# Accumulating the last W_o products in PSUM onto partial sums carried there by identity products

## The chip, the cores and the metric

The kernel runs on all 8 cores of one Trainium2 chip. Each core computes its own share of the output and nothing is exchanged between cores. The metric is the device time in microseconds of the slowest core. The profile is one execution, shown for the slowest of its cores (core 1); every core runs the same program on its own data.

## The reference, cut to what matters

The model has two batches of 2048 tokens of width 256, in fp32:

```python
x = x + attn_a(layernorm(x))     # linear attention, 16 heads of 64, no softmax
x = x + ffn(layernorm(x))        # x @ weight.T + pooled(x) @ disha
x = x + attn_b(layernorm(x))     # causal softmax attention, 16 heads of 16, rotary, biases, W_o
x = x + ffn(layernorm(x))
```

The last two lines decide the end of the kernel: a core takes the weighted values of its own tokens ("the context"), adds the value bias, multiplies by W_o (`wo_w`), adds `wo_b` and the residual x, and then applies the normalised ffn: `y = x3 + (x3 @ weff) * rs`, where `weff` is the ffn weight with the pooled part and the mean folded in and `rs` is one over the deviation of the row.

## The kernel before, in words

A core owns 512 tokens of one batch, as every fourth token of its 2048 tokens. It first computes layers one to three for all 2048 tokens, since it needs keys and values of all of them. After that come 96 attention steps (8 blocks of 4 heads x 256 own tokens; a step is one block of 128 keys): TensorE computes scores (L1090), ScalarE the exponentials (L652), GpSimd zeroes the future keys in steps on the diagonal (L452), and TensorE weighs the values (L1106), two steps behind the scores. Between steps the maxima of later blocks, and what closes an earlier block, are placed by a table (`CLOSING`, `maxima_plan`). All engines run lists of instructions in the order in which the code issues them, and semaphores say when one may begin.

The 512 own tokens are two halves of 256 (two tiles of 128 each). The first half is finished beside the attention steps of the second. For the second half, the context of heads 0 to 7 (chunk 0 of the contraction) is also multiplied by W_o beside the steps: `("wo", 1)` adds it to `xo` (L812), which then holds residual + bias + the chunk-0 part, token by token. `("turn", 1)` transposes `xo` and leaves it in `x3T` (L818), feature by feature. So there are two partial sums, `xo` (tokens on partitions) and `x3T` (features on partitions), and both still lack the product of chunk 1, whose last block of heads is only ready after step 96.

What comes after the last step is a single line of work: DVE copies the weighted values out (L900), TensorE turns them back (L1048), DVE divides by the sums (L796, L799), TensorE transposes the context (L936), ScalarE adds the bias (L659), TensorE multiplies by W_o, once per token tile (L954, two products of 256 columns into banks 2 and 3) and once feature by feature (L1262, two products of 256 columns into bank 4). DVE adds the first two to `xo` (L918) and the other to `x3T` (L924), takes the statistics of `xo` (L920, L926, aggregated at L674), ScalarE takes the root (L476), DVE its reciprocal (L680), TensorE multiplies `x3T` by `weff` (L954, four products), and DVE forms y (L910). SyncE stores each tile as it is ready (L367). Three times in this line TensorE issues four transposes of the identity matrix into bank 1 (`idle_turns`, L1246) whose result nobody reads.

Of the kernel before, what the change touches and what calls it, by code (L numbers as in the profile page):

```python
# [17 lines left out]
ACT = mybir.ActivationFunctionType  # L18
# [3 lines left out]
B, S, D = 2, 2048, 256  # L22
CORES = 8
SHARE = CORES // B
P = 128
KC = D // P
TILES = S // P
GT = 4
# [42 lines left out]
QB = OWN // HALVES  # L71
# [8 lines left out]
PV_LAG = 2  # L80
BACK_LAG = PV_LAG + 2
ROOM = 0
IDLE_TURNS = 4
CLOSING = {("ctx", 0): -7, ("wo", 0): -4, ("turn", 0): -3, ("ffn", 0): 1, ("ctx", 1): 4, ("wo", 1): 6, ("turn", 1): 8}

FIRST_TILE = {FIRST_STEP[-1] - 6: ("wo", 0), FIRST_STEP[-1] - 1: ("ffn", 0)}
# [65 lines left out]
MAX_INDEX = {t: m for m, t in enumerate(MAX_ORDER)}  # L152
# [8 lines left out]
def core_program(nc, ctx, io, out):  # L161
# [3 lines left out]
    def sem(name):  # L165
        return ctx.enter_context(nc.semaphore(name))
# [6 lines left out]
    wq, wk, wv, wo = (wqkvo[:, :, i, :] for i in range(4))  # L173
    weff = sb("weff", [P, KC, D])
# [6 lines left out]
    ident = sb("ident", [P, P])  # L181
    ident_b = sb("ident_b", [P, P], BF16)
    eps = sb("eps", [P, 1])
    st = sb("st", [P, len(LN) + 1, GT, 6])
# [47 lines left out]
    ctxT = xT3[:, 0, :, :]  # L232
    x3T = xT3[:, 1, :, :]
# [14 lines left out]

    TP, TB, KB, MB = 0, 2, 4, 6
    OV = KB  # L250
    T1B = (TB, MB)

    def ring_bank(m):
# [4 lines left out]
    def ring_wait(m):  # L258
# [24 lines left out]
    mx_ok, mx_done, nm_ok, high_ok, m_first, m_in = (  # L283
        sem(n) for n in ("mx_ok", "mx_done", "nm_ok", "high_ok", "m_first", "m_in"))
    sc_ok, p_ok, hid_ok, pv_ok, o_done, rec_ok = (sem(n) for n in ("sc_ok", "p_ok", "hid_ok", "pv_ok", "o_done", "rec_ok"))
    own_bias, c_tr, c_sb, wo_ok, x3_ok, ff_ok, y_ok, stored = (
        sem(n) for n in ("own_bias", "c_tr", "c_sb", "wo_ok", "x3_ok", "ff_ok", "y_ok", "stored"))


    OUT = [16 * (K_PARTS.count(p) + Q_PARTS.count(p)) for p in range(3)]  # L290
# [2 lines left out]
    CLOSE = len(LN)  # L293
# [178 lines left out]
    def _(act):  # L472
        def deviation(e, tiles=slice(0, GT), count=None):

            act.wait_ge(var_ok, (e if count is None else count) + 1)
            act.activation(sd[:, e, tiles], mv[:, e, tiles, 1], ACT.Sqrt, bias=eps[:, 0:1]).then_inc(sd_ok, 1)  # L476
# [180 lines left out]
        deviation(CLOSE, slice(0, 2), CLOSE)  # L657
        act.wait_ge(c_tr, 1)
        act.activation(ctxT[:, KC - 1, QB:], ps[:, 0, QB:], ACT.Identity, bias=biases[:, 2, KC - 1:KC]).then_inc(c_sb, 1)  # L659
        deviation(CLOSE, slice(2, 4), CLOSE + 1)  # L660


    @block.vector
    def _(dve):
# [232 lines left out]
        last = len(BLOCKS) - 1  # L897
# [5 lines left out]
        def finish(half, product_of):  # L903
            tiles = slice(2 * half, 2 * half + 2)
            scale_of(CLOSE, tiles, CLOSE + half)
            dve.wait_ge(rs_ok, CLOSE + half + 1)
            for t, j in enumerate((2 * half, 2 * half + 1)):
                if half == 1:
                    dve.wait_ge(ff_ok, t + 1)
                dve.scalar_tensor_tensor(xo[:, j, :], product_of(t), rs[:, CLOSE, j:j + 1], xo[:, j, :],  # L910
                                         ALU.mult, ALU.add).then_inc(y_ok, 1)
# [3 lines left out]

        for t in range(2):
            dve.wait_ge(wo_ok, t + 1)
            dve.tensor_tensor(xo[:, 2 + t, :], ps[:, TB + t, t * D:(t + 1) * D], xo[:, 2 + t, :], ALU.add).then_inc(x3_ok, 1)  # L918
        dve.wait_ge(x3_ok, 2)
        dve.bn_stats(st[:, CLOSE, 2, :], xo[:, 2, :]).then_inc(stats, 1)  # L920
        dve.wait_ge(wo_ok, 3)
        for t in range(2):
            to = x3T[:, :, QB + t * P:QB + (t + 1) * P]
            dve.tensor_tensor(to, ps[:, OV, :].rearrange("p (c t) -> p c t", c=KC)[:, :, t * P:(t + 1) * P], to,  # L924
                              ALU.add).then_inc(x3_ok, 1)
        dve.bn_stats(st[:, CLOSE, 3, :], xo[:, 3, :]).then_inc(stats, 1)  # L926
        aggregate(CLOSE, range(2, 4), CLOSE * GT + 2)
        finish(1, lambda t: ps[:, MB + t, t * D:(t + 1) * D])


    @block.tensor
    def _(pe):
# [18 lines left out]
        def token_major(j, bank, lhsT, w, chunks=range(KC)):  # L951

            for c in chunks:
                last = pe.matmul(ps[:, bank, (j % 2) * D:(j % 2 + 1) * D], lhsT[:, c, j * P:(j + 1) * P], w[:, c, :],  # L954
                                 start=(c == chunks[0]), stop=(c == chunks[-1]))
            return last
# [263 lines left out]
        for s, (n, kb) in enumerate(STEPS):  # L1220
# [20 lines left out]
                bank_of_maxima(item)  # L1241
            if s + 1 in FIRST_TILE:
                first_tile(FIRST_TILE[s + 1])
        def idle_turns():
            for _ in range(IDLE_TURNS):
                pe.transpose(ps[:, 1, 0:P], ident[:, :], ident[:, :])  # L1246

        for s in range(len(STEPS) - PV_LAG, len(STEPS)):
            weigh(s)
        idle_turns()  # L1250
        bank_of_maxima(("back", len(BLOCKS) - 1))
        idle_turns()


        pe.wait_ge(mx_done, len(MAX_ORDER))
        transposes(0, 1, lambda j: vals[:, j, :], range(KC - 1, KC)).then_inc(c_tr, 1)
        idle_turns()
        pe.wait_ge(c_sb, 1)
        for t in range(2):
            token_major(2 + t, TB + t, ctxT, wo, range(KC - 1, KC)).then_inc(wo_ok, 1)  # L1260
        for c in range(KC):
            last = pe.matmul(ps[:, OV, c * QB:(c + 1) * QB], wo[:, KC - 1, c * P:(c + 1) * P], ctxT[:, KC - 1, QB:],  # L1262
                             start=True, stop=True)
        last.then_inc(wo_ok, 1)
        for t in range(2):
            pe.wait_ge(x3_ok, 3 + t)
            token_major(2 + t, MB + t, x3T, weff).then_inc(ff_ok, 1)


# [64 lines left out]
```

## Time and profile before

| | |
|---|---|
| time, median of 3 runs | 257.64 us (255.98, 257.67, 257.64) |
| time of the profiled execution | 256.83 us |
| its span on the slowest core (first to last instruction) | 254.9 us |
| spans of the 8 cores | 253.2 to 254.9 us |
| TensorE matmul busy | 233.1 us, 91% |
| VectorE (DVE) busy | 168.9 us, 66% |
| ScalarE (ACT) busy | 133.4 us, 52% |
| GpSimd (POOL) busy | 79.0 us, 31% |

The shares are averages over stages. For the last ten microseconds the views that tell are the chain of waits, read in order of time, and the timeline. In the timeline an fp32 product shows as two MATMUL records (x4 is two products), a transpose as one. Records overlap: a record's length is longer than the distance to the next one. Time outside the span (256.83 - 254.9 = 1.9 us) is launch and end.

### The profile page before, as it was taken

The numbers are of one execution on the slowest core, as the hardware profiler recorded it, in microseconds if no ns is written. First come the engines' busy times: TensorE is split into PE (matmuls) and PEld (weight loads), VectorE is DVE, ScalarE is ACT, GpSimd is POOL, SyncE is SP. The second block draws the span as 40 slices with busy tenths as digits, with TensorE's granted clock in tenths as the row PEclk, the third lists the DMA queues.
The fourth block names the chain that finished last, engine by engine and source line by source line (L and its number), as shares of the span: only waits on it lengthen the run. The fifth ranks groups of instructions, "written<-read, shape, count | busy, mean of one in ns | idle before, by whom it ended". The sixth has DMA issues, their size and how long they took to land.

```text
span 254.9 us, 6641 instructions; the slowest of 8 cores (253.2 to 254.9 us)
## 1 busy us (share of the span) xinstructions
PE 233.1 (91%) x2573; PEld 156.0 (61%) x2573; DVE 168.9 (66%) x434; ACT 133.4 (52%) x219; POOL 79.0 (31%) x104
## 2 busy tenths in 40 slices
PE   0899999999899999888898989999999999899985
PEld 0798488888758586434454545665555555566553
DVE  1651240788717999756899799979889879232235
ACT  2685130032583566633636443676676675458750
POOL 4002000000015184983999632471221212112210
PEclk9999999999999999999999799999999999999999
DMA  6999970000000625801732532300000000000002
GB/s 155 264 335 271 293 284 13 21 0 3 1 0 0 182 78 134 227 3 39 191 85 69 146 105 20 89 3 3 3 3 3 3 3 3 1 3 1 4 3 82
DMA packets 21121, 19.89 MB, mean 78 GB/s; under 512 B 8034, under 2 KB 20066, under 8 KB 20962
## 3 DMA queue, kind: packets, MB, share of 16 engines
q1 hardware_dynamic: 21054, 19.45, 27.3%
q8 instruction: 22, 0.36, 0.6%
q14 instruction: 9, 0.07, 0.1%
q10 hardware_dynamic: 36, 0.00, 0.0%
HBM read 10.37 MB, written 0.52 MB: 43 GB/s over the span
## 4 chain that ended last, share of the span: by engine, by line
PE 57%; DVE 16%; POOL 10%; issue 8%; ACT 5%; DMA 2%; SPq 1%; POOLq 0%; DVEq 0%; ACTq 0%
PE ps L954 11%; PE ps L1090 10%; PE ps L1106 9%; PE ps L1034 7%; PE ps L1116 5%; DVE pm L783 5%; PE ps L936 3%; PE ps L1169 3%; PE ps L1130 3%; POOL region_p L424 2%; POOL region_p L405 2%; POOL region_p L415 2%; POOL hml L434 2%; DMA x<-in_x 2%; ACT hml L533 2%
## 5 line engine op out<-in xcount | busy, mean ns | idle before, releaser
L652 ACT ACTIVATE region_p<-ps 128x1024 f32<-128x1024 f32 (+3 forms) x96 | 69.2, 772 | 43.9 <-PE ps L1090 43.8
L783 DVE TENSOR_REDUCE pm<-ps 128x1 f32<-128x512 f32 (+3 forms) x128 | 76.2, 634 | 13.7 <-PE ps L1034 8.3
L1034 PE MATMUL ps<-region_k,qst 96*32 96x512 bf16 (+3 forms) x640 | 49.2, 355 | 5.7 <-DVE pm L783 4.2
L452 POOL TENSOR_TENSOR region_p<-region_p,seen 128x128 int32<-128x128 int32 x64 | 28.6, 457 | 74.7 <-ACT region_p L652 74.7
L1106 PE MATMUL ps<-region_p,vu 128*17 128x256 f32 (+7 forms) x768 | 39.0, 322 | 0.5 <-ACT region_p L652 0.4
L1090 PE MATMUL ps<-qst,region_k 98*128 98x256 bf16 (+7 forms) x384 | 38.9, 244 | 0.6 <-ACT region_p L652 0.4
L1090 PEld LDWEIGHTS ps<-qst,region_k 98*128 98x128 bf16 x384 | 30.0, 98 | 12.6 <-ACT region_p L652 4.9
L1106 PEld LDWEIGHTS ps<-region_p,vu 128*17 128x17 f32 x768 | 20.1, 97 | 16.6 <-ACT region_p L652 1.8
L1034 PEld LDWEIGHTS ps<-region_k,qst 96*32 96x32 bf16 x640 | 14.2, 95 | 23.7 <-DVE pm L783 11.8
L405 POOL TENSOR_TENSOR region_p<-region_p,region_r 128x1024 f32<-128x1024 f32 x4 | 9.5, 2370 | 43.8 <-ACT region_p L517 43.8
L954 PE MATMUL ps<-wqkvo,region_t 128*128 128x256 f32 x80 | 20.2, 391 | 0.5 <-DVE region_t L808 0.4
L1116 PE MATMUL ps<-region_k 128*128 128x256 f32 (+1 forms) x64 | 13.7, 377 | 7.2 <-ACT region_k L559 7.2
L483 ACT ACTIVATE region_p<-ps 128x512 f32<-128x512 f32 x16 | 8.6, 587 | 17.9 <-PE ps L936 17.9
L780 DVE CUSTOM_DVE_ANT_0 ps<-ps,masks 128x128 f32<-128x128 f32 (+3 forms) x32 | 15.7, 491 | 2.2 <-PE ps L1034 1.9
L1116 PEld LDWEIGHTS ps<-region_k 128*128 128x128 f32 x64 | 11.9, 226 | 8.5 <-issue 7.2
L954 PEld LDWEIGHTS ps<-wqkvo,region_t 128*128 128x128 f32 x80 | 14.2, 190 | 3.4 <-issue 0.9
L1007 PE MATMUL ps<-region_t,wqkvo 128*128 128x512 f32 x32 | 14.8, 599 | 0.0
L954 PE MATMUL ps<-weff,region_p 128*128 128x256 f32 x64 | 14.5, 380 | 0.0
L954 PE MATMUL ps<-m_sb,region_p 128*128 128x256 f32 x60 | 13.4, 379 | 0.0
L954 PEld LDWEIGHTS ps<-weff,region_p 128*128 128x128 f32 x64 | 11.9, 190 | 1.9 <-issue 0.4
L954 PEld LDWEIGHTS ps<-m_sb,region_p 128*128 128x128 f32 x60 | 11.3, 190 | 1.5
L434 POOL TENSOR_TENSOR hml<-region_p,hml 128x1280 bf16<-128x1280 f32 x4 | 11.5, 2868 | 1.9 <-ACT hml L540 1.9
(129 smaller groups left out, 286.8 us busy)
## 6 DMA issues: line engine op xcount, KB each, us to landing
region_k<-hml SPq DMA_DIRECT2D x24, 256.0 KB, 3.2
region_r<-in_rope SPq DMA_DIRECT2D x1, 2048.0 KB, 15.5
x<-in_x SPq DMA_DIRECT2D x3, 512.0 KB, 9.7
qst<-hml SPq DMA_DIRECT2D x24, 64.0 KB, 2.8
region_k<-in_wvT_a SPq DMA_DIRECT2D x1, 1024.0 KB, 14.9
region_k<-in_wkT_a SPq DMA_DIRECT2D x1, 1024.0 KB, 16.5
region_k<-in_woT_a SPq DMA_DIRECT2D x1, 1024.0 KB, 19.7
region_k<-in_wq_a SPq DMA_DIRECT2D x4, 256.0 KB, 8.8
```

Of the source, the lines that this page charges most:

```text
L405: pool.tensor_tensor(kc[g % 2][:, :, 0:GTOK], kf[:, :, 0:GTOK], rope[:, 0:1, cols].to_broadcast([P, KC, GTOK]), ALU.mult).then_inc(cos_ok, 1)
L434: pool.tensor_tensor(hml[:, 2, :, :], kc[g % 2], hml[:, 1, :, :], ALU.subtract).then_inc(low_ok, 1)
L452: pool.tensor_tensor(tile, tile, seen[:, :].unsqueeze(1).to_broadcast([P, HG, OT]), ALU.mult).then_inc(hid_ok, 1)
L652: act.activation(prob[:, s % SLOTS_P, :, off:], ps[:, bank:bank + 2, :].rearrange("p b (h t) -> p (b h) t", t=QB)[:, :, off:], ACT.Exp, sc ...
L780: dve.tensor_tensor_reduce(bank[:, 0:keys], bank[:, 0:keys], mask_q[:, GTOK - keys:], 1.0, 3 * NEG, ALU.add, ALU.max, to).then_inc(mx_done, 1)
L783: dve.tensor_reduce(to, bank[:, 0:keys], AX.X, ALU.max).then_inc(mx_done, 1)
L954: last = pe.matmul(ps[:, bank, (j % 2) * D:(j % 2 + 1) * D], lhsT[:, c, j * P:(j + 1) * P], w[:, c, :], start=(c == chunks[0]), stop=(c == ...
L1007: last = pe.matmul(ps[:, bank, :], wk[:, c, n * P:(n + 1) * P], xt[:, c, :], start=(c == 0), stop=(c == KC - 1))
L1034: last = pe.matmul(ps[h * COLS:(h + 1) * COLS, bank, 0:keys], qst[0:KROWS, u * HG + h, (j * GT + a) * OT:(j * GT + a + 1) * OT], kst[0:KRO ...
L1090: last = pe.matmul(to[:, off:], kst[:, u * HG + h, kb * P:(kb + 1) * P], qst[:, u * HG + h, half * QB + off:(half + 1) * QB], start=True, ...
L1106: last = pe.matmul(ps[h * COLS:h * COLS + VW, OV, off:QB], vu[:, kb, u * HG + h, :], prob[:, s % SLOTS_P, h, off:], start=(kb == 0), stop= ...
L1116: last = pe.matmul(ps[:, KB + c, c * P:D], tile[:, c * P:(c + 1) * P], tile[:, c * P:D], start=(g == 0 and j == 0), stop=(g == GROUPS - 1 ...
```

## The change

The identity transposes are gone. In their place TensorE multiplies the partial sums by the identity matrix, which puts them into PSUM: `x3T` tile by tile into banks 7 and 1 (`carry_turned`), `xo` tile by tile into banks 2 and 3 (`carry`). The last W_o products then accumulate there. The feature-by-feature products come first and are cut by token tile: four of 128 columns instead of two of 256. ScalarE copies the sums out of PSUM into `x3T` (new line 663) and `xo` (new line 667), in place of DVE's four additions. DVE takes the statistics straight from PSUM.

```diff
 def core_program:
+    TURNED = (MB + 1, 1)
+    FFN = (MB, MB - 1)
 ...
     @block.scalar
         act.wait_ge(c_tr, 1)
         act.activation(ctxT[:, KC - 1, QB:], ps[:, 0, QB:], ACT.Identity, bias=biases[:, 2, KC - 1:KC]).then_inc(c_sb, 1)
+        for t in range(2):
+            act.wait_ge(turned_ok, t + 1)
+            act.activation(x3T[:, :, QB + t * P:QB + (t + 1) * P], ps[:, TURNED[t], 0:QB].rearrange("p (c n) -> p c n", c=KC),
+                           ACT.Copy).then_inc(x3_ok, 1)
+        for t in range(2):
+            act.wait_ge(stats, CLOSE * GT + 3 + t)
+            act.activation(xo[:, 2 + t, :], ps[:, TB + t, t * D:(t + 1) * D], ACT.Copy).then_inc(x3_ok, 1)
         deviation(CLOSE, slice(2, 4), CLOSE + 1)
 ...
     @block.vector
                 if half == 1:
+                    dve.wait_ge(x3_ok, 3 + t)
                     dve.wait_ge(ff_ok, t + 1)
 ...
         for t in range(2):
             dve.wait_ge(wo_ok, t + 1)
-            dve.tensor_tensor(xo[:, 2 + t, :], ps[:, TB + t, t * D:(t + 1) * D], xo[:, 2 + t, :], ALU.add).then_inc(x3_ok, 1)
-        dve.wait_ge(x3_ok, 2)
-        dve.bn_stats(st[:, CLOSE, 2, :], xo[:, 2, :]).then_inc(stats, 1)
-        dve.wait_ge(wo_ok, 3)
-        for t in range(2):
-            to = x3T[:, :, QB + t * P:QB + (t + 1) * P]
-            dve.tensor_tensor(to, ps[:, OV, :].rearrange("p (c t) -> p c t", c=KC)[:, :, t * P:(t + 1) * P], to,
-                              ALU.add).then_inc(x3_ok, 1)
-        dve.bn_stats(st[:, CLOSE, 3, :], xo[:, 3, :]).then_inc(stats, 1)
+            dve.bn_stats(st[:, CLOSE, 2 + t, :], ps[:, TB + t, t * D:(t + 1) * D]).then_inc(stats, 1)
         aggregate(CLOSE, range(2, 4), CLOSE * GT + 2)
 ...
     @block.tensor
-        def idle_turns():
-            for _ in range(IDLE_TURNS):
-                pe.transpose(ps[:, 1, 0:P], ident[:, :], ident[:, :])
-
+        def carry_turned(t):
+            for c in range(KC):
+                pe.matmul(ps[:, TURNED[t], c * P:(c + 1) * P], ident[:, :], x3T[:, c, QB + t * P:QB + (t + 1) * P],
+                          start=(c == 0), stop=False)
+
+        def carry(t):
+            pe.matmul(ps[:, TB + t, t * D:(t + 1) * D], ident[:, :], xo[:, 2 + t, :], start=True, stop=False)
+
+        pe.wait_ge(mx_done, MAX_INDEX["turn", 1] + 1)
+        carry_turned(0)
         for s in range(len(STEPS) - PV_LAG, len(STEPS)):
             weigh(s)
-        idle_turns()
+        carry_turned(1)
         bank_of_maxima(("back", len(BLOCKS) - 1))
-        idle_turns()
+        carry(0)
         pe.wait_ge(mx_done, len(MAX_ORDER))
         transposes(0, 1, lambda j: vals[:, j, :], range(KC - 1, KC)).then_inc(c_tr, 1)
-        idle_turns()
+        carry(1)
         pe.wait_ge(c_sb, 1)
         for t in range(2):
-            token_major(2 + t, TB + t, ctxT, wo, range(KC - 1, KC)).then_inc(wo_ok, 1)
-        for c in range(KC):
-            last = pe.matmul(ps[:, OV, c * QB:(c + 1) * QB], wo[:, KC - 1, c * P:(c + 1) * P], ctxT[:, KC - 1, QB:],
-                             start=True, stop=True)
-        last.then_inc(wo_ok, 1)
+            for c in range(KC):
+                last = pe.matmul(ps[:, TURNED[t], c * P:(c + 1) * P], wo[:, KC - 1, c * P:(c + 1) * P],
+                                 ctxT[:, KC - 1, QB + t * P:QB + (t + 1) * P], start=False, stop=(c == KC - 1))
+            last.then_inc(turned_ok, 1)
         for t in range(2):
-            pe.wait_ge(x3_ok, 3 + t)
-            token_major(2 + t, MB + t, x3T, weff).then_inc(ff_ok, 1)
+            last = pe.matmul(ps[:, TB + t, t * D:(t + 1) * D], ctxT[:, KC - 1, QB + t * P:QB + (t + 1) * P], wo[:, KC - 1, :],
+                             start=False, stop=True)
+            last.then_inc(wo_ok, 1)
+        for t in range(2):
+            pe.wait_ge(x3_ok, 1 + t)
+            token_major(2 + t, FFN[t], x3T, weff).then_inc(ff_ok, 1)
```

The instructions of TensorE from the last weighing of values (L1106) to the end of the program, before. `region_r` holds `xo`, the values and the copied-out sums; `region_t` holds the context `ctxT` and `x3T`; `wqkvo` holds W_o. A row counts instructions of the code, each of which is two records where it is an fp32 product.

```order
L1106 MATMUL ps<-region_p,vu 17x32 x3
L1246 MATMUL ps<-ident 128x128 x4
L1048 MATMUL ps<-ident,region_r 128x128 [waits o_done,mx_done]
L1048 MATMUL ps<-ident,region_r 128x128
L1246 MATMUL ps<-ident 128x128 x4
L936 MATMUL ps<-ident,region_r 128x128 [waits mx_done]
L936 MATMUL ps<-ident,region_r 128x128
L1246 MATMUL ps<-ident 128x128 x4
L954 MATMUL ps<-wqkvo,region_t 128x256 [waits c_sb]
L954 MATMUL ps<-wqkvo,region_t 128x256
L1262 MATMUL ps<-region_t,wqkvo 128x256 x2
L954 MATMUL ps<-weff,region_t 128x256 [waits x3_ok]
```

The same place after (line numbers are those of the changed program: L1107 is L1106 of before, L1049 is L1048, L937 is L936, L955 is L954):

```order
L1107 MATMUL ps<-region_p,vu 17x32 x3
L1248 MATMUL ps<-region_t,ident 128x128 x2
L1049 MATMUL ps<-ident,region_r 128x128 [waits o_done,mx_done]
L1049 MATMUL ps<-ident,region_r 128x128
L1253 MATMUL ps<-region_r,ident 128x256
L937 MATMUL ps<-ident,region_r 128x128 [waits mx_done]
L937 MATMUL ps<-ident,region_r 128x128
L1253 MATMUL ps<-region_r,ident 128x256
L1270 MATMUL ps<-region_t,wqkvo 128x128 [waits c_sb]
L1270 MATMUL ps<-region_t,wqkvo 128x128 x3
L1274 MATMUL ps<-wqkvo,region_t 128x256 x2
L955 MATMUL ps<-weff,region_t 128x256 [waits x3_ok]
```

Each group of four transposes has become two products of 128 columns or one of 256, and the feature-by-feature products (L1270) now stand ahead of the token-by-token ones (L1274). Two more identity products of 128 columns stand ahead of the last two steps of weighing, behind a wait for `("turn", 1)`.

The last instructions of ScalarE, after (before, the three ACTIVATE rows that stay, L477 twice and L660, stood alone, as L476 and L659):

```order
L477 ACT_TABLE_LOAD
L477 ACTIVATE sd<-mv,eps 128x2 [waits var_ok]
L660 ACTIVATE region_t<-ps,biases 128x256 [waits c_tr]
L663 ACTIVATE region_t<-ps 128x2x128 [waits turned_ok] x2
L667 ACTIVATE region_r<-ps 128x256 [waits stats] x2
L477 ACTIVATE sd<-mv,eps 128x2 [waits var_ok]
```

The root of the second half's deviation now stands behind four copies. No second table load comes with them.

## Rows read from the trace of the kernel before

**Rows 1.** Cores view: span and mean granted clock of two cores.

```profile
core 1: 254.9 us, clock 0.993
core 4: 253.2 us, clock 1.000
```

**Rows 2.** Chain of waits, core 1, from 244 us: start us, length us, what.

```profile
245.10 0.59 PE ps L1246 x4
...
245.73 0.42 PE ps L1048 x2
...
247.24 0.48 ACT region_t L659
...
247.77 0.71 PE ps L954 x2
...
248.51 0.42 DVE region_r L918
...
249.40 0.43 DVE st L920
249.83 0.41 DVE region_t L924
...
250.28 2.01 PE ps L954 x8
```

**Rows 3.** Timeline, core 1, 236 to 256 us: start, length, instruction, [idle before <-releaser].

```profile
238.16 0.69 DVE L818 COPY region_t<-ps 128x512 f32<-128x512 f32 x1 [1.40 <-PE ps L936]
...
244.06 0.62 PE L1106 MATMUL ps<-region_p,vu 128*17 128x256 f32 x8 [0.35 <-ACT region_p L652]
...
244.85 0.25 PE L1106 MATMUL ps<-region_p,vu 128*17 128x32 f32 x8 [0.17 <-POOL region_p L452]
...
245.16 0.43 DVE L900 COPY region_r<-ps 128x256 f32<-128x256 f32 x1 [6.31 <-PE ps L1106]
...
247.04 0.60 PE L1246 MATMUL ps<-ident 128*128 128x128 f32 x4
...
250.47 0.42 DVE L926 BATCH_NORM_STATS2 st<-region_r 128x6 f32<-128x256 f32 x1
250.93 0.25 DVE L674 BATCH_NORM_AGGREGATE mv<-st 128x2 f32<-128x6 f32 x2
251.21 0.29 ACT L476 ACTIVATE sd<-mv,eps 128x2 f32<-128x2 f32 x1 [3.49 <-DVE mv L674]
251.54 0.17 DVE L680 RECIPROCAL rs<-sd 128x2 f32<-128x2 f32 x1 [0.36 <-ACT sd L476]
251.74 1.06 DVE L910 SCALAR_TENSOR_TENSOR region_r<-ps,rs,region_r 128x256 f32<-128x256 f32 x2
```

**Rows 4.** Timeline of TensorE, 97.56 to 135 us: unbroken products of 128 and 256 columns.

```profile
98.85 1.05 PE L1013 MATMUL ps<-region_t,wqkvo 128*128 128x128 f32 x8
...
121.82 1.99 PE L954 MATMUL ps<-wqkvo,region_t 128*128 128x256 f32 x8
```

**Rows 5.** Source lines 1013 and 954: record lengths, ns min/median/max.

```profile
L1013 PE MATMUL ps<-region_t,wqkvo x32: 273/275/377, 73.7 to 116.7; 128*128 128x128 f32 x32
L954 PE MATMUL ps<-wqkvo,region_t x4: 379/379/483, 247.8 to 248.5; 128*128 128x256 f32 x4
```

**Rows 6.** Groups by line and shape, ScalarE: busy us, mean ns of one.

```profile
L633 ACT ACTIVATE region_r<-ps 128x256 f32<-128x256 f32 x7 | 2.7, 387 | 0.3 <-PE ps L1106 0.3
```

**Rows 7.** Groups by line and shape, VectorE, PSUM and SBUF input.

```profile
L910 DVE SCALAR_TENSOR_TENSOR region_r<-ps,rs,region_r 128x256 f32<-128x256 f32 x2 | 1.0, 484 | 0.1
L910 DVE SCALAR_TENSOR_TENSOR region_r<-xn,rs,region_r 128x256 f32<-128x256 f32 x2 | 0.9, 482 | 0.0
```

**Rows 8.** Table of stretches, core 1: busy by engine, PEclk, DMA share, GB/s.

```profile
138.50:142.00 3.50, 2.46 (x45) 1.23 (x37) 3.34 (x9) 2.43 (x4) 2.95 (x4) 1.00 0.83 219
142.00:145.40 3.40, 3.40 (x34) 2.11 (x34) 2.53 (x8) 0.30 (x2) 2.37 (x3) 0.50 0.32 87
...
244.00:248.00 4.00, 3.42 (x33) 2.22 (x34) 1.88 (x6) 2.23 (x5) 0.45 (x1) 1.00 0.02 4
```

More of the change, by code:

```diff
@@ L82 @@
 ROOM = 0
-IDLE_TURNS = 4
 CLOSING = {("ctx", 0): -7, ("wo", 0): -4, ("turn", 0): -3, ("ffn", 0): 1, ("ctx", 1): 4, ("wo", 1): 6, ("turn", 1): 8}
@@ L285, in core_program @@
     sc_ok, p_ok, hid_ok, pv_ok, o_done, rec_ok = (sem(n) for n in ("sc_ok", "p_ok", "hid_ok", "pv_ok", "o_done", "rec_ok"))
-    own_bias, c_tr, c_sb, wo_ok, x3_ok, ff_ok, y_ok, stored = (
-        sem(n) for n in ("own_bias", "c_tr", "c_sb", "wo_ok", "x3_ok", "ff_ok", "y_ok", "stored"))
+    own_bias, c_tr, c_sb, wo_ok, turned_ok, x3_ok, ff_ok, y_ok, stored = (
+        sem(n) for n in ("own_bias", "c_tr", "c_sb", "wo_ok", "turned_ok", "x3_ok", "ff_ok", "y_ok", "stored"))
     OUT = [16 * (K_PARTS.count(p) + Q_PARTS.count(p)) for p in range(3)]
@@ L917, in _ @@
             dve.wait_ge(wo_ok, t + 1)
-            dve.tensor_tensor(xo[:, 2 + t, :], ps[:, TB + t, t * D:(t + 1) * D], xo[:, 2 + t, :], ALU.add).then_inc(x3_ok, 1)
-        dve.wait_ge(x3_ok, 2)
-        dve.bn_stats(st[:, CLOSE, 2, :], xo[:, 2, :]).then_inc(stats, 1)
-        dve.wait_ge(wo_ok, 3)
-        for t in range(2):
-            to = x3T[:, :, QB + t * P:QB + (t + 1) * P]
-            dve.tensor_tensor(to, ps[:, OV, :].rearrange("p (c t) -> p c t", c=KC)[:, :, t * P:(t + 1) * P], to,
-                              ALU.add).then_inc(x3_ok, 1)
-        dve.bn_stats(st[:, CLOSE, 3, :], xo[:, 3, :]).then_inc(stats, 1)
+            dve.bn_stats(st[:, CLOSE, 2 + t, :], ps[:, TB + t, t * D:(t + 1) * D]).then_inc(stats, 1)
         aggregate(CLOSE, range(2, 4), CLOSE * GT + 2)
-        finish(1, lambda t: ps[:, MB + t, t * D:(t + 1) * D])
+        finish(1, lambda t: ps[:, FFN[t], t * D:(t + 1) * D])
     @block.tensor
```

## The prediction

> **What bounds the kernel now.** I read the cores view first. The slowest core spans 254.9 us, the fastest 253.2 [rows 1]: all cores do the same work, and what sets the time is the length of the one program, not a straggler with more to do. Part of the difference is the clock: core 1 has one stretch of 3.4 us at 0.50 of the full clock, which is the lower level, 1.2 GHz, in the middle of the kernel [rows 8], and core 4 has none. The change touches nothing there.
>
> Then the chain of waits at the end [rows 2]. After the last weighing of values there is no second stream of work to hide behind: from 245.10 to the last VectorE instruction every piece is released by the piece ahead of it, with 0.01 to 0.05 us between them. So whatever the change takes off this line comes off the time one for one, and whatever it adds is paid in full. The line has two parts. From 245.10 to 247.24 it is the way of the last heads' context; only the filler transposes (L1246) are changed in it. From 247.77 (first W_o product) to 252.80 (251.74 plus 1.06, the end of y [rows 3]) it is the part that the change rewrites: 5.03 us. Behind it stands the last store, about 2.1 us to the end of the span (254.9 - 252.8), which I leave as it is.
>
> In the 5.03 us TensorE runs 16 records and stands still for 0.5 us, waiting for VectorE's six operations of some 0.42 us: two additions (L918), statistics (L920), two additions (L924), statistics. The products with weff start at 250.28 and end at 252.29 (2.01 later [rows 2]); the last y, 0.48 long, ends at 252.80, so it waits for them. So the bound of this stretch is VectorE first, then TensorE.
>
> **The cost of each part.** Time below counts from the start of the first W_o product.
>
> *TensorE.* Eight unbroken records of 128 columns take 1.05 us, the last being 0.275 long, so they stand (1.05 - 0.275) / 7 = 0.11 us apart. Eight of 256 columns take 1.99 us, with a first record that is 0.10 longer and a last of 0.379: (1.99 - 0.10 - 0.379) / 7 = 0.215 us apart [rows 4, 5]. The first record after a wait costs 0.10 us more in both shapes [rows 5]. The changed order after the wait for the context is 8 records of 128 columns (four products L1270), then 4 of 256 (two products L1274), then 8 of 256 with weff. If nothing stops TensorE:
> - turned tile 0: 0.10 + 3 x 0.11 + 0.275 = 0.71; tile 1: 0.44 later, 1.15
> - token products: records from 0.99; tile 0 done at 0.99 + 0.215 + 0.379 = 1.58, tile 1 at 2.01
> - weff: records from 1.85; tile 0 done at 1.85 + 3 x 0.215 + 0.379 = 2.87, tile 1 at 3.73.
>
> The number of columns is the same as before (two times 256 became four times 128), so TensorE loses nothing by the cut, and it wins the first turned tile early.
>
> *ScalarE.* A plain copy of 128x256 out of PSUM takes 0.387 us (L633 [rows 6]); the nearest other row is the biased one, 0.48 in the chain (L659 [rows 2]). The new copies have no bias, so I take 0.39 and keep 0.47 as the upper end. Copies into x3T: 0.74 to 1.13, and, since tile 1 is there at 1.15, 1.18 to 1.57. TensorE wants them at 1.85 and 2.71: **it does not wait any more**, and the 0.5 us of standstill goes.
>
> *VectorE.* Four additions go (L918 and L924, 1.7 us), nothing comes. The statistics stay, now read from PSUM, which no row shows for that operation. Bounds: the second operation that the trace has in both forms, L910, takes 484 ns from PSUM and 482 from SBUF [rows 7], so I take 0.42, as L926 has it from SBUF [rows 3], and L910's 0.48 as an upper end. Statistics: 1.61 to 2.03 and 2.05 to 2.47; aggregation (0.25 [rows 3]) to 2.74.
>
> By the Trainium skill, "VectorE: DVE Perf Modes", section on the TRN2 errata, an input in PSUM costs a fixed 120 cycles against 58 for one in SBUF, at 0.96 GHz 65 ns more. By that rule (the pair of L910 rows does not show the difference) both statistics would grow by 0.065 us and the end would come 0.13 us later than in my sum.
>
> *The new order on ScalarE.* The copies into xo wait for the statistics of their tile: 2.06 to 2.45, 2.50 to 2.89. Behind them in ScalarE's list stands the root, whose input is ready at 2.74; it now starts at 2.92, some 0.15 late, and ends at 3.21 (0.29 [rows 3]). Reciprocal 3.24 to 3.41, y of tile 2 from 3.44 to 3.92, y of tile 3 (its product is ready at 3.73) from 3.93 to 4.42. So **VectorE and ScalarE's list still set the end**, by 0.2 us over the TensorE path (3.73 + 0.02 + 0.48 = 4.23).
> The rewritten part takes 4.42 in place of 5.03: **-0.61 us**. With copies of 0.47 the two in front of the root cost 0.16 more: -0.45. At best TensorE sets the end: -0.80.
>
> *The fillers.* Four filler transposes take 0.60 us (L1246 at 247.04 [rows 3]). Ahead of L1048 they were late: VectorE had copied at 245.59 (245.16 + 0.43), L1048 started at 245.73. Two products of 128 columns occupy 4 x 0.11 = 0.44 us, so L1048 can start 0.04 us behind the copy, some 0.08 earlier: **-0.08 us**. The other two sets are followed by waits that end later than either filler: a product of 256 columns is 2 x 0.215 = 0.43. They cost nothing, covered by L799 and by L659; uncovered they would cost 0.43 each.
>
> *carry_turned(0)* stands ahead of the last two weighings. Its wait is long over (x3T was written at 238.16 to 238.85). Its 0.44 us fall into TensorE's wait of 0.35 us for ScalarE's exponentials; the rest of about 0.1 moves the weighing at 244.06, but that at 244.85 waits for GpSimd, with 0.17 us to spare [rows 3]. So nothing, as long as those two waits stand; without them 0.44.
>
> **Sum:** -0.61 - 0.08 = -0.69, say 0.7 us less. Against the profiled execution: 256.83 - 0.7 = 256.1. The median of the runs shown, 257.64, lies 0.8 above that execution; from it: 256.9. I put the forecast between, at 256.5. It is 0.3% of the time.
>
> **The rivals.**
> 1. *ScalarE becomes the bound.* Four copies stand between the bias and the root, and each is at least 0.39. If a copy takes as long as L659 or longer, or if the statistics read PSUM more slowly, the root slips further. The price is two copies for each added time: at 0.47, 0.16 us; with statistics of 0.48 twice 0.06, or 0.12, more. Gain 0.3 to 0.4 in place of 0.7: 256.8. For it: the root already waits in my sum. Against: L633 is the same shape out of the same memory. Chance 0.15.
> 2. *The clock falls in the tail, slower than before.* The filler transposes keep TensorE busy between short waits: in 244 to 248 it is busy 3.42 of 4.00 us and the granted clock is 1.00; in the stretch 138.5 to 142 it was busy 2.46 of 3.50 and the clock then fell to 0.50 for 3.4 us [rows 8]. The change takes out 3 x 0.60 and puts in 3 x 0.43 in the tail. Should the clock fall as the W_o products start, the distances between records would double: 8 x 0.11 + 12 x 0.215 = 3.5 us become 7.0. Price +3.5 less the gain of 0.7: +2.8, or 259.3 to 260.4 from the two bases, 1.1% slower. It decides if the lower clock begins ahead of about 248 us; from 251 on there is nothing left for it to stretch. Against it: busy time falls by only 0.5 us in 4, to about 73%, and the W_o and weff products now follow each other without the standstill. Chance 0.05. By the Trainium skill, "TensorE: Matmul & The Clock Gate", Part 4 on the PE-mode transpose, a transpose does not count as busy the way a product does; by that rule the products would hold the clock better than the fillers did, and this rival would lose its ground (the trace shows 1.00 with the transposes, so it speaks neither way).
> 3. *The cover at the front fails.* carry_turned(0) pushes the last weighing, or a carry sits in front of the transpose it precedes. Each costs up to 0.44 us, which takes back most of the gain: 257.0. Against: both waits in rows 3. Chance 0.05.
> 4. *The gain is not seen on the slowest core,* since a stretch of lower clock falls on another core or one more appears in the middle. That moves a run by up to 1.7 us (half of 3.4) either way, and the runs before already spread by 1.7. Chance 0.07.
>
> **How the numbers follow.** Forecast (gain 0.45 to 0.9 us) 0.68, rivals 0.15, 0.05, 0.05, 0.07. A measurement of this kernel can tell some 1% (2.6 us) from no change; the forecast and rivals 1 and 3 lie far within. Faster by over 1% needs a lucky spread of runs, 0.04; slower takes rival 2 and the same of rival 4, 0.06; within 1% 0.90. The range goes from the fastest run before less the largest gain, 255.98 - 0.9 = 255.1, to the slowest, 257.67, plus 0.3 for a lost cover: 258.0. It leaves out rival 2 and the ends of rival 4.
>
> **What would show it.** Right: in the chain TensorE runs from the first L1270 record to the last with weff in about 3.7 us with no idle time; L663 at 0.39; the two L667 copies directly ahead of the root, and y of tile 3 ending 4.4 us after the first L1270 record. L1248 records ahead of the last weighings with the one at its old distance to GpSimd's row. Wrong: idle time ahead of the weff products (released by L663), statistics well over 0.43, or a PEclk below 1.00 before 251 us. The forecast fails as a whole if the chain no longer ends in this line.

## The result and the profile after

The changed kernel takes 256.5 us (median of 19 runs), the kernel before 257.31 beside it; the ratio is 0.9966, 95% interval 0.995 to 0.9982. That is 0.9 us less, with 0.5 to 1.3 us in the interval, and the interval holds the 0.7 us that the profile shows below. Both medians are of all 19 runs; the ratio leaves out 4 runs of the changed kernel and 2 of the kernel before that fell in a slower state of the chip, all at 273 us or more. A second comparison on another chip (12 runs) gave 0.9967 (0.9943 to 0.9991). The profiled execution took 256.21 us, its slowest core 254.4.

The cores view of the changed kernel:

```profile
core 3: 251.2 us, clock 1.000
core 4: 254.4 us, clock 0.993
core 6: 253.3 us, clock 0.993
```

Comparing these spans with those of [rows 1] says little, because two things differ between cores: when they reach the first products of keys (68.2 to 70.2 us in this execution), and whether a stretch of 3.4 us at half clock falls into the middle. What can be compared to 0.01 us is the line behind the last exponential, which is the same on all cores of one kernel. Its chain of waits after (core 4; start, length, what; line numbers of the changed program):

```profile
245.26 0.64 PE ps L1248 x4
245.90 0.41 PE ps L1049 x2
...
247.40 0.48 ACT region_t L660
...
247.92 1.16 PE ps L1270 x8
249.08 0.45 PE ps L1274 x2
...
249.55 0.88 DVE st L927 x2
...
250.45 0.38 ACT region_r L667
250.83 0.20 ACT sd L477
...
251.06 0.18 DVE rs L688
...
251.26 0.47 DVE region_r L919
...
251.78 0.48 DVE region_r L919
```

Against [rows 2]: the additions L918 and L924 are gone from the chain, and so is TensorE's standstill ahead of the weff products. The chain no longer names the weff products, but the last y still waits for them, as e7 and e5 show below. From the first W_o product to the end of y it is 247.92 to 252.26, 4.34 us, where it was 5.03. Ahead of it nothing has changed: 3.60 us from the end of the last exponential to that product in both kernels, on all cores within 0.01. Behind it, the last store and the end take 2.14 us (254.4 - 252.26) as before. So the whole gain, 0.69 us, lies in the rewritten stretch.

The timeline of the same stretch (start, length, instruction, idle before and its releaser) shows who waits:

```profile
247.92 1.16 PE L1270 MATMUL ps<-region_t,wqkvo 128*128 128x128 f32 x8
248.67 0.83 ACT L663 ACTIVATE region_t<-ps 128x256 f32<-128x256 f32 x2 [0.80 <-PE ps L1270]
...
248.92 1.03 PE L1274 MATMUL ps<-wqkvo,region_t 128*128 128x256 f32 x4
249.55 0.86 DVE L927 BATCH_NORM_STATS2 st<-ps 128x6 f32<-128x256 f32 x2 [1.70 <-PE ps L1274]
...
249.78 1.89 PE L955 MATMUL ps<-weff,region_t 128*128 128x256 f32 x8
250.02 0.81 ACT L667 ACTIVATE region_r<-ps 128x256 f32<-128x256 f32 x2 [0.52 <-DVE st L927]
250.45 0.25 DVE L682 BATCH_NORM_AGGREGATE mv<-st 128x2 f32<-128x6 f32 x2
250.73 0.30 ACT L477 ACTIVATE sd<-mv,eps 128x2 f32<-128x2 f32 x1
...
251.26 1.00 DVE L919 SCALAR_TENSOR_TENSOR region_r<-ps,rs,region_r 128x256 f32<-128x256 f32 x2
```

TensorE runs from 247.92 without an idle row. The root L477 starts at 250.73: 0.03 us behind the end of the aggregation (250.70) and 0.10 ahead of the end of the copy that the chain names in front of it (250.45 + 0.38). The chain follows ScalarE's own list there, but the time says that VectorE released it.

### The profile page after: what moved, and what is told of

It is laid out like the page before. It is cut to its first block, busy times and chain, and to the rows that moved or that the text cites. A ratio compares the mean times of both kernels' runs of the same rounds, so it can differ in the third digit from the quotient of the medians.

```text
span 254.4 us, 6650 instructions; the slowest of 8 cores (251.2 to 254.4 us)
## 1 busy us (share of the span) xinstructions
PE 232.9 (92%) x2577; PEld 155.7 (61%) x2577; DVE 167.4 (66%) x430; ACT 134.7 (53%) x223; POOL 79.1 (31%) x104
## 4 chain that ended last, share of the span: by engine, by line
PE 56%; DVE 15%; POOL 10%; issue 7%; ACT 6%; DMA 4%; SPq 1%; DVEq 0%; POOLq 0%; ACTq 0%
PE ps L1091 11%; PE ps L955 10%; PE ps L1107 10%; PE ps L1035 8%; DVE pm L791 4%; PE ps L1117 3%; PE ps L937 3%; DMA x<-in_x 3%; PE ps L1170 3%; PE ps L1131 3%; POOL region_p L425 2%; POOL region_p L406 2%; POOL region_p L416 2%; POOL hml L435 2%; ACT hml L534 2%
## 5 line engine op out<-in xcount | busy, mean ns | idle before, releaser
L1107 PE MATMUL ps<-region_p,vu 128*17 128x256 f32 (+7 forms) x768 | 39.0, 322 | 0.0
L1107 PEld LDWEIGHTS ps<-region_p,vu 128*17 128x17 f32 x768 | 20.1, 98 | 16.0 <-issue 2.4
L1117 PE MATMUL ps<-region_k 128*128 128x256 f32 (+1 forms) x64 | 12.9, 361 | 7.8 <-ACT region_k L560 6.0
L955 PE MATMUL ps<-wqkvo,region_t 128*128 128x256 f32 x76 | 19.1, 390 | 0.4 <-DVE region_t L816 0.4
L1117 PEld LDWEIGHTS ps<-region_k 128*128 128x128 f32 x64 | 11.1, 212 | 9.4 <-issue 6.0
L955 PEld LDWEIGHTS ps<-wqkvo,region_t 128*128 128x128 f32 x76 | 13.6, 190 | 3.0 <-issue 0.9
L955 PE MATMUL ps<-weff,region_p 128*128 128x256 f32 x64 | 14.5, 380 | 0.0
L955 PE MATMUL ps<-m_sb,region_p 128*128 128x256 f32 x60 | 13.4, 379 | 0.0
L955 PEld LDWEIGHTS ps<-weff,region_p 128*128 128x128 f32 x64 | 11.9, 190 | 1.9 <-issue 0.4
L955 PEld LDWEIGHTS ps<-m_sb,region_p 128*128 128x128 f32 x60 | 11.3, 190 | 1.5
```

The source lines that it names most:

```text
L1107: last = pe.matmul(ps[h * COLS:h * COLS + VW, OV, off:QB], vu[:, kb, u * HG + h, :], prob[:, s % SLOTS_P, h, off:], start=(kb == 0), stop= ...
L1117: last = pe.matmul(ps[:, KB + c, c * P:D], tile[:, c * P:(c + 1) * P], tile[:, c * P:D], start=(g == 0 and j == 0), stop=(g == GROUPS - 1 ...
```

## The experiments

Unless said otherwise, "stretch" is first W_o product to end of y (before 5.03, changed 4.34 us), read from each core's timeline; it differs by at most 0.02 us between the cores of one kernel where the clock is full. e2, e3, e4, e6, e7 and e8 were executed once each: of them this line is read on all eight cores, and not the time. In e2, e3 and e4 filler transposes stand behind the weighings where a carry is left out.

**e1: the kernel before without its fillers.**

```diff
-IDLE_TURNS = 4
+IDLE_TURNS = 0
```

> The kernel before with the filler transposes (L1246) left out and nothing in their place. My theory after the result: the fillers hold up nothing. L1048 started 0.14 us behind the copy it waits for in the kernel before (245.59 to 245.73) and 0.15 behind it in the changed one (245.74 to 245.89), although shorter work stood ahead of it, so here too it starts 0.12 to 0.15 us behind the copy; the line from the last exponential to the end of y stays at 8.6 us and the time within 0.1 us of before. My prediction's step said: L1048 starts 0.04 us behind the copy, 0.08 us gained at each place, at most 0.1 in all. The clock rival says: without the fillers TensorE's granted clock falls to 0.50 ahead of the last products, and the tail grows by 2 to 3 us.

Ratio 1.0103 (1.005 to 1.0155). The fillers hold nothing up: the chain of core 0 has the copy, and L1048 again 0.14 us behind it with no filler in between. (The profile's "issue" is time in which the engine waited for nothing that it shows.)

```profile
245.00 0.44 DVE region_r L900
245.44 0.14 issue
245.57 0.42 PE ps L1048 x2
```

But the clock rival, which I had given 0.05 for the changed kernel, is what happens here. The table of stretches of core 0 (length, busy us of PE, PEld, DVE, ACT, POOL with counts, granted clock, DMA share, GB/s):

```profile
244.00:246.00 2.00, 1.18 (x18) 0.39 (x15) 0.42 (x1) 1.59 (x3) 0.46 (x1) 1.00 0.00 0
246.00:248.00 2.00, 0.83 (x4) 0.57 (x5) 1.45 (x5) 0.47 (x1) 0.00 (x0) 1.00 0.03 8
248.00:250.00 2.00, 2.00 (x7) 1.63 (x6) 1.28 (x3) 0.00 (x0) 0.00 (x0) 0.57 0.38 131
250.00:252.00 2.00, 1.48 (x4) 0.67 (x4) 1.17 (x4) 0.00 (x0) 0.00 (x0) 0.50 0.00 0
252.00:254.00 2.00, 2.00 (x7) 1.56 (x6) 0.81 (x4) 0.30 (x1) 0.00 (x0) 0.50 0.00 0
```

TensorE was busy 2.0 of 4 us from 244 to 248, then the clock is at the lower level (1.2 GHz) through both sets of products, W_o and weff. The stretch is 7.96 us on core 0, 6.67, 6.65 and 6.44 on cores 2, 3 and 7, and 5.02 on the four others. By the Trainium skill, "TensorE: Matmul & The Clock Gate", Part 4 on the PE-mode transpose, transposes do not count as busy the way products do; this run speaks against that for these fillers, since twelve transposes make the difference between 1.00 on all cores and 0.50 on four.

**e11: the changed kernel without its carries.** The expectation was taken from e1.

```diff
-        carry_turned(0)
-        carry_turned(1)
-        carry(0)
-        carry(1)
 ... (and start=True in the last W_o products)
```

> The changed kernel without its six identity products and without fillers: the sums then hold the last W_o part alone. Theory (taken from e1, where four of eight cores ran at 0.50 of the clock in the tail once the fillers were gone): the carries do the fillers' work on the clock, so without them some cores show a clock of 0.50 behind the last weighing, their first product to end of y takes 5.5 to 7 us in place of 4.34, and the time is 1 to 3 us above the changed kernel. Rival (the changed tail is dense enough without them): all cores at 4.34 us and 0.997 of before.

Ratio 1.0047 (1.0021 to 1.0072), against 0.9966 and 0.9967 with the carries. The kernel leaves out the partial sums, so its output is not the right one. Cores 0, 3, 5 and 6 keep 4.34 us, cores 1, 2, 4 and 7 take 5.99 to 6.03. On core 1:

```profile
246.00:248.00 2.00, 0.97 (x4) 0.74 (x5) 1.32 (x5) 0.47 (x1) 0.00 (x0) 0.87 0.00 0
248.00:250.00 2.00, 2.00 (x10) 1.91 (x9) 0.00 (x0) 0.77 (x2) 0.00 (x0) 0.50 0.41 139
250.00:252.00 2.00, 2.00 (x8) 1.69 (x8) 1.11 (x4) 0.74 (x3) 0.00 (x0) 0.77 0.00 0
```

So the identity products do two jobs: they bring the partial sums into PSUM, and they keep the clock that the removed fillers kept. On core 4 of the changed kernel TensorE is busy 3.68 of 4 us from 244 to 248 (3.42 before [rows 8]), not 73% as rival 2 had it.

**e2, e3, e4: the parts alone.** Order only (e2), order and token side (e3), order and feature side (e4). In e2 and e3 VectorE adds the turned products, in e2 and e4 it adds the token products:

```diff
 # e2, e3: in place of carry_turned and ScalarE's L663
+        for t in range(2):
+            to = x3T[:, :, QB + t * P:QB + (t + 1) * P]
+            dve.wait_ge(turned_ok, t + 1)
+            dve.tensor_tensor(to, ps[:, TURNED[t], 0:QB].rearrange("p (c n) -> p c n", c=KC), to, ALU.add).then_inc(x3_ok, 1)
 # e2, e4: in place of carry and ScalarE's L667, statistics from xo behind both
+            dve.tensor_tensor(xo[:, 2 + t, :], ps[:, TB + t, t * D:(t + 1) * D], xo[:, 2 + t, :], ALU.add)
```

> Only the order of the changed kernel: the feature-by-feature W_o products first, cut by token tile, then the token-by-token ones. Nothing is carried in PSUM: VectorE makes all four additions and the fillers stay. From the first W_o product to the end of y it was 5.03 us before and 4.34 in the changed kernel. My theory (VectorE's additions between the products and the statistics are the bound): additions at 0.74 to 1.16, 1.18 to 1.60, 1.61 to 2.03, 2.05 to 2.47, statistics to 3.35, aggregation 3.60, root 3.93, reciprocal 4.1, y to 5.1: no gain, 5.0 to 5.1 us. Rival (the gain is that TensorE no longer waits ahead of the weff products): they start at 1.85 here as well, and y ends by 4.4 to 4.5.

> The changed kernel with the feature side undone: no x3T is carried to PSUM, VectorE adds the feature-by-feature products to x3T, fillers stand in place of those two carries. The token side stays (xo carried, statistics from PSUM, ScalarE copies xo). My theory: VectorE is idle until the token products are there at 1.6 us, so the two additions fit (0.75 to 1.6) and the first statistics start at 1.63: the stretch is 4.34 to 4.4 us, the whole gain. Rival (ScalarE's copies of the feature side are needed): statistics start after 1.8 and the stretch is 4.6 or more.

> The changed kernel with the token side undone: x3T is carried and copied out by ScalarE, but VectorE adds the token products to xo and takes its statistics from SBUF, and fillers stand in place of the xo carries. My theory (the token side makes the gain): additions 1.60 to 2.47, statistics to 3.35, aggregation 3.6, root 3.93, y to 5.1 us: no gain although TensorE is done with weff at 3.75. Rival (TensorE's wait was the bound): y ends at 4.3 to 4.5 us.

Stretch: e2 5.00, e3 4.34, e4 5.00 us, each on all eight cores within 0.01. The token side with the new order is the whole gain; ScalarE's copies on the feature side add nothing to it. Two timelines show why. In e2 (core 1) TensorE is where it is in the changed kernel, but VectorE has four additions ahead of the statistics:

```profile
249.00 0.87 DVE L920 TENSOR_TENSOR region_t<-ps,region_t 128x256 f32<-128x256 f32 x2 [0.82 <-PE ps L1272]
...
249.88 0.86 DVE L923 TENSOR_TENSOR region_r<-ps,region_r 128x256 f32<-128x256 f32 x2
250.11 1.89 PE L954 MATMUL ps<-weff,region_t 128*128 128x256 f32 x8
250.77 0.75 DVE L926 BATCH_NORM_STATS2 st<-region_r 128x6 f32<-128x256 f32 x2
```

In e3 (core 2) the first two additions end 0.01 us before the token products are there, in time in which VectorE had nothing to do:

```profile
249.64 0.87 DVE L924 TENSOR_TENSOR region_t<-ps,region_t 128x256 f32<-128x256 f32 x2 [0.82 <-PE ps L1273]
249.89 1.03 PE L1277 MATMUL ps<-wqkvo,region_t 128*128 128x256 f32 x4
250.52 0.86 DVE L927 BATCH_NORM_STATS2 st<-ps 128x6 f32<-128x256 f32 x2
```

The three runs do not tell what the token side would give in the old order, in which the weff products of the kernel before start 2.51 us behind the first W_o product in place of 1.86; that was not tried.

**e6 and e7: ScalarE's list in front of the root.**

```diff
 # e6
-        for t in range(2):
+        for t in range(1):
             act.wait_ge(stats, CLOSE * GT + 3 + t)
             act.activation(xo[:, 2 + t, :], ps[:, TB + t, t * D:(t + 1) * D], ACT.Copy).then_inc(x3_ok, 1)
 # e7
+        act.activation(vals[:, 0, :], ps[:, TB + 1, D:2 * D], ACT.Copy)
         deviation(CLOSE, slice(2, 4), CLOSE + 1)
```

> The changed kernel without ScalarE's second copy into xo (tile 3 keeps the sum without the last W_o part), so that the root stands behind one copy less. My prediction's step (the root waits behind the copies): it starts 0.1 us or more earlier against VectorE's aggregation and the stretch from the first W_o product to the end of y is 4.2 us. My theory after the result (the root was released by the aggregation, 0.03 us behind its end, while the copy still ran): no change, 4.3 to 4.35 us.

> The changed kernel with one more 128x256 copy out of PSUM on ScalarE, ahead of the root, its result read by nobody. If ScalarE's list has no slack left at this point, the root starts 0.4 us later and the stretch is 4.7 us. If the list had slack worth a copy, it stays at 4.34.

e6: 4.34 us (4.33 to 4.35), nothing changed; the root is now plainly released by VectorE.

```profile
250.19 0.29 ACT L477 ACTIVATE sd<-mv,eps 128x2 f32<-128x2 f32 x1 [0.33 <-DVE mv L682]
```

e7: 4.48, between my two values. The root starts 0.29 us behind the aggregation in place of 0.03, so the list has about 0.1 us of slack and then passes a copy on. y of tile 2 starts 0.26 us later, the end comes only 0.14 later, since y of tile 3 did not start at once in the changed kernel. The two y operations take 1.00 us there (251.26 to 252.26), and here, with nothing between them, 0.88 (core 0):

```profile
252.12 0.88 DVE L920 SCALAR_TENSOR_TENSOR region_r<-ps,rs,region_r 128x256 f32<-128x256 f32 x2
```

So in the changed kernel the second of them waits some 0.12 us for something other than VectorE. That points at TensorE, which e5 shows.

**e8: the first carry behind the weighings.**

```diff
-        carry_turned(0)
         for s in range(len(STEPS) - PV_LAG, len(STEPS)):
             weigh(s)
+        carry_turned(0)
         carry_turned(1)
```

> The changed kernel with the first carry of x3T (L1248, two products of 128 columns) moved from ahead of the last two weighings to behind them. Theory of the prediction (the waits of 0.35 and 0.17 us at the last weighings cover it, and behind them nothing does): the eight records take 0.9 us from the last weighing on, L1049 starts 0.2 to 0.35 us later than in the changed kernel, and the line from the last exponential to the end of y grows from 7.92 to 8.1 to 8.25 us. Rival (the copy of 0.42 us that L1049 waits for covers them too): unchanged, 7.9.

From the last exponential to the end of y 8.21 us in place of 7.94 (the 7.92 above is counted from the table load, which starts 0.02 us behind the exponential): 0.27 more, all of it ahead of L1049, the stretch itself 4.34. The cover is real where the change put the carry, and gone behind the weighings.

**e5: interleaved.** TensorE: turned tile 0, both token products, turned tile 1; ScalarE: root ahead of the last copy.

```diff
-        (turned 0, turned 1, token 0, token 1)
+        turned_last(0)
+        (token 0, token 1)
+        turned_last(1)
 ...
+        turned_out(0)
+        out(0)
+        turned_out(1)
+        deviation(CLOSE, slice(2, 4), CLOSE + 1)
+        out(1)
```

> The changed kernel in another order: on TensorE turned tile 0, both token products, turned tile 1, then weff; on ScalarE the root ahead of the last copy. Statistics then start at 1.15 us in place of 1.63. If statistics, root and reciprocal are what sets the end, y ends when TensorE lets it: products with weff done at 3.75, end at 4.23 to 4.25 us in place of 4.34, 0.1 us gained over the changed kernel. Rival: the order of ScalarE's list (copy of xo tile 0 ahead of x3T tile 1) makes the second weff products wait, 4.4 us or more.

Missed: the stretch is 4.34 us, no gain (ratio 0.9985, 0.9959 to 1.0012). The order works, y of tile 2 is done early, and then VectorE waits for the product (core 1):

```profile
249.59 1.89 PE L961 MATMUL ps<-weff,region_t 128*128 128x256 f32 x8
...
250.76 0.48 DVE L925 SCALAR_TENSOR_TENSOR region_r<-ps,rs,region_r 128x256 f32<-128x256 f32 x1 [0.17 <-ACT region_r L668]
251.59 0.48 DVE L925 SCALAR_TENSOR_TENSOR region_r<-ps,rs,region_r 128x256 f32<-128x256 f32 x1 [0.35 <-PE ps L961]
```

The last y starts 2.00 us behind the first weff record, 0.11 behind the modelled end of the last one; in the changed kernel also 2.00 (249.78 to 251.78). In e5 VectorE's aggregation is done 0.45 us earlier than in the changed kernel (2.33 in place of 2.78 us behind the first W_o product), and the end does not move. So TensorE allows 4.34 us and no less. VectorE's own line would allow 4.22: y of tile 2 starts at 3.34, and the pair takes 0.88 where nothing holds it (e7). The end of the changed kernel is set by TensorE, with 0.12 us to spare on VectorE.

**e9 and e10: folding the last W_o part into weff.** Since x3 is the partial sum plus context times W_o, its product with weff is (partial sum x weff) + context x (W_o x weff). The bracket on the right is computed once in the middle of the kernel, and TensorE's 20 records behind the context become 4, then 2 and 6.

```diff
+        for c in range(KC):      # two transposes, ScalarE copies them to woT_last
+            last = pe.transpose(ps[:, 0, c * P:(c + 1) * P], wo[:, KC - 1, c * P:(c + 1) * P], ident[:, :])
+        for c in range(KC):      # ScalarE copies the result to folded
+            last = pe.matmul(ps[:, 1, 0:D], woT_last[:, c, :], weff[:, c, :], start=(c == 0), stop=(c == KC - 1))
 ... (tail: token products, then per tile t)
+            last = pe.matmul(ps[:, FFN[t], t * D:(t + 1) * D], ctxT[:, KC - 1, QB + t * P:QB + (t + 1) * P], folded[:, :],
+                             start=False, stop=True)
```

> The last W_o part is multiplied by weff beforehand (two transposes, two products of 256 columns and two ScalarE copies, placed between the products of the last group of keys, 105 to 118 us, where TensorE waits for VectorE and GpSimd some 0.6 us in four). The weff products of the partial sums are made ahead of the context, or after the token products; x3T is not completed any more. After the context TensorE has 2 token products, then y needs one product for tile 0 and three for tile 1. Theory: statistics from 0.72 us, root from 1.9, y of tile 2 from 2.4, end 3.4 to 3.5 us in place of 4.34, and nothing lost in the middle: 0.9 us less than the changed kernel, 0.993 to 0.994 of before. Rival: TensorE is the bound where the folding is done too, and its 1.2 us of products and waits come on top: no gain over the changed kernel.

The stretch is 3.45 us as expected, and the ratio 0.9997 (0.9977 to 1.0017): all of it is lost again. From the first products of keys to the first scores the changed kernel takes 54.5 to 54.6 us on every core, e9 55.6 to 55.7. The timeline of TensorE (core 1) names half of it, a new wait for ScalarE's copy of the folded matrix, which stood at the end of ScalarE's list:

```profile
124.83 0.82 PE L1095 MATMUL ps<-qst,region_k 98*128 98x256 bf16 x8 [0.61 <-ACT folded L636]
```

> The folded kernel of e9 with the folding spread over waits: the two transposes ahead of the first maxima of the last group (TensorE waited 0.39 us there in the changed kernel), one product ahead of the transposed maxima (wait of 0.41), one behind them (0.38), and ScalarE's copy of the folded matrix ahead of the values' copies in place of behind them (the first scores waited 0.61 us for it in e9). Theory (e9 lost in the middle what it won at the end, some 1.0 us, by that wait and by 0.87 us of products in one piece): the first maxima to the first scores take 24.5 us as in the changed kernel (25.6 in e9), the end stays at 3.45 us, and the time is 0.8 us below the changed kernel, 0.993 to 0.994 of before. Rival (TensorE sets the pace there in any case): 25.1 us or more between those two, and half of the gain at most.

e10: ratio 0.9974 (0.9944 to 1.0003), stretch 3.45. Keys to first scores is 54.7 us on four cores, as the theory had it, and 55.3 to 55.7 on the other four, where the first scores now wait for a transfer of the maxima's rows (core 1):

```profile
125.22 0.82 PE L1111 MATMUL ps<-qst,region_k 98*128 98x256 bf16 x8 [0.82 <-DMA qst<-m_row]
```

The folding products did not push this transfer back: its source (`m_row`) is written 50.1 to 50.2 us behind the first products of keys on the late cores as on the others, and as in the changed kernel. The transfer itself is issued late, 2.3 to 3.0 us behind its source in place of 1.4, because the transfers ahead of it in SyncE's list took 0.8 to 1.6 us longer (on core 1 two of them took 2.86 us, on core 0 1.30). All eight cores of the changed kernel and of e9 lack that delay; why four cores of e10 have it is open.

Both readings of my expectation are thus half right. Against the changed kernel no gain is measured: 0.9974 against 0.9967, with intervals that overlap. The runs' own records hint at some: cores at a full clock have a median span of 251.9 us in e10, 252.2 in the changed kernel, 252.5 in e9, and before 252.85 beside these two and 253.0 beside e10, which ran on another chip. A place for the folding that delays neither ScalarE's copy nor the transfers was not tried.

**The changed kernel again.**

> The changed kernel again, beside the next two on the same chip: 0.995 to 0.998 of before.

0.9967, and 4.34 us on all eight cores. Its cores at a full clock have a median span of 252.2 us, those of before beside it 252.85: 0.65 less, the size of the gain in the chain. Cores with one low stretch (mean clock 0.993) take 253.9, with two (0.987) 254.6, and the slowest core, which is the time, had at least one such stretch in 11 of 12 runs. This is why single runs spread by 2 us around a change of 0.7.

## Why the prediction was right, and where it was not

- **The end is one line, paid one for one.** Right: the line lost 0.69 us, and the ratio agrees. That the sum also said 0.69 is in part luck: it was 0.61 for the stretch and 0.08 for L1048, and it was 0.69 and 0.00. That the median came out at the forecast of 256.5 is luck too, since the forecast stood midway between two bases 0.8 us apart.
- **TensorE's schedule.** Right to 0.01 to 0.03 us: first copy out at 0.75 (0.74), token products from 1.00 (0.99), weff from 1.86 (1.85), no standstill. The end of it was 0.11 short: the last product is usable at 3.86, not 3.73, and the end that TensorE allows is 4.34, not 4.23 (e5).
- **"VectorE and ScalarE's list still set the end, by 0.2 us."** Wrong: TensorE sets it, by 0.12 us (4.34 against 4.22). Three terms were off: TensorE's last product 0.11 too early, y of tile 2 0.10 too late (3.44 against 3.34), and the two y operations end to end (0.97), where they take 0.88 (e7). The stretch term of 0.61 was 0.08 too small for these reasons together. The best case of 0.80 does not exist either: 0.69 is all that TensorE allows with these products.
- **ScalarE's copies at 0.39.** Right: 0.384.
- **Statistics from PSUM at 0.42.** Nearly: 0.432. The rule of the Trainium skill in "VectorE: DVE Perf Modes" (62 more cycles for a PSUM input), by which each would take 0.065 us more, did not hold here: 432 ns against 418 to 428 from SBUF.
- **"The root starts some 0.15 late, behind the copies."** Wrong: the root starts 0.03 behind the aggregation while the copy's record is still open, and taking a copy away changes nothing (e6). This list of ScalarE is not the sum of its record lengths; one more copy costs 0.26 us at the root (e7), not 0.38. For the end it made no difference, since TensorE holds the last y: starting y of tile 2 0.10 later would have ended the pair at 3.44 + 0.88 = 4.32.
- **"L1048 can start some 0.08 earlier."** Wrong: 0.00. The fillers did not hold it. It starts 0.13 to 0.15 us behind its copy with four transposes, two products or nothing in front (e1). Other instructions of this chain start 0.02 to 0.06 behind what releases them; L1048 is one that waits for two semaphores, but whether that is the reason was not tried. This miss and that of the stretch cancel in the sum.
- **Carry at the weighings costs nothing.** Right: the last weighing ends 0.94 us behind the last exponential, 0.93 before, and moved behind it the carry costs 0.27 (e8).
- **What makes the gain.** I had named VectorE first, TensorE's standstill second. Ending the standstill while VectorE still adds the token products gives 0.03 us (e2, e4), so the second alone is not enough. That the first alone is enough is not shown: e3, which has the whole gain, has no standstill either, and in the kernel before the last y waited for the weff products too. The changed order costs nothing and may be needed.
- **Rival 2, the clock.** It did not come, but my argument against it counted wrongly: I had TensorE's busy time fall to 73%, it rose to 3.68 of 4 us, because a carry of 256 columns fills 0.60 us of records as four transposes do, and the first carry fills the waits at the weighings. That the danger is real, e1 and e11 show. The price was too high for this kernel: 3.5 us for a lower clock to the end, where e11 lost 1.7 on the cores that it hit, since the clock came back before the end; e1 lost 1.4 to 2.9. (Its lower time, 259.3, was counted from the forecast; from the profiled execution it is 259.6.)

## What to carry to other kernels

At a serial end, look for the engine whose operations stand between the last product and the first value of the next reduction, and let PSUM do its additions: carry the partial sum in by an identity product while TensorE waits anyway. Then stop when the next bound is reached; undoing the parts one at a time shows which of them pays nothing by itself, and moving one engine's work earlier (e5) or later (e7) shows which engine sets the end. The filler work in front of this chain of products could be replaced by useful work but not dropped, and a saving at the end that needs preparation in the middle is only a saving if the preparation is ahead of nobody's wait.

## What was unexpected about the hardware

Without TensorE work between the short waits, half of the cores (cores 0, 2, 3 and 7 in e1, cores 1, 2, 4 and 7 in e11) had their clock at 0.50 behind the gaps and the others kept 1.00, in the same execution with the same instructions: stretches of 5.02 and 7.96 us side by side. A small ScalarE operation started 0.28 us into a copy of 0.38. Two y operations of 0.48 on VectorE took 0.88 together where nothing held them.
